# Turning units in pairs in the projection stage of a three-hop graph convolution

## The diff under test

From unit 11 on TensorE turns two units, one after the other, and then projects two; before that it goes on as it was, one at a time. x has six places instead of four; the two new ones are the halves of place 4 of A. Statistics are taken four units ahead instead of three. The tile of A that is loaded first goes to place 5 and the second to place 4, and so for the two tiles that follow them in these places; the second tile is loaded behind unit 28 instead of unit 27.

```diff
 A_SLOT = [
-    4, 5, 6, 7, 8, 0, 1, 2, 3, 4, 5, 6, 7, 8, ...
+    5, 4, 6, 7, 8, 0, 1, 2, 3, 5, 4, 6, 7, 8, ...
-XIN = 4
+XIN = 6
+ALONE = 10
-FIRST_LOADS = {16: 0, 27: 1, 29: 2, 30: 3}
+FIRST_LOADS = {16: 0, 28: 1, 29: 2, 30: 3}
-        x_in = [x_more[:, :], r_sum[:, 1, :], r_sum[:, 2, :], r_sum[:, 3, :]]
+        x_in = [x_more[:, :], r_sum[:, 1, :], r_sum[:, 2, :], r_sum[:, 3, :],
+                a_raw[:, YOUT, 0:W], a_raw[:, YOUT, W:2 * W]]
@@ wait_slot, on SyncE
+                elif slot == YOUT:
+                    sp.wait_ge(turned, UNITS - 2)
@@ TensorE
             for u in range(2, UNITS):
-                if u + 1 < UNITS:
+                if u < ALONE:
                     turn(u + 1)
+                elif u % 2 == 0:
+                    for v in range(u + 1, min(u + 3, UNITS)):
+                        turn(v)
                 project(u)
@@ VectorE
-                if u + 3 < UNITS:
+                if u == ALONE - 4:
                     stats(u + 3)
+                ahead = u + 3 if u < ALONE - 4 else u + 4
+                if ahead < UNITS:
+                    stats(ahead)
```

## The computation

```python
# x: (8, 2048, 128), adj: (2048, 2048), weight: (128, 128, 7), all float32
h = jnp.maximum(_layernorm(x, axis=-1), 0.0)
# _chebyshev(adj, h, 3): carry = adj @ carry, three times, each result kept
parts = [h[..., None], _chebyshev(adj, h, 3), _chebyshev(adj, h, 3)]
x_all = jnp.concatenate(parts, axis=3)
y = jnp.einsum('bnik,iok->bno', x_all, weight)
return x + y
```

## Baseline

| | |
|---|---|
| median of 3 runs | 967.77 us (965.08 to 968.04) |
| profiled execution | 966.15 us, span 964.4 us |
| TensorE busy | 956.9 us, 99% of the span |
| VectorE, ScalarE, GpSimd busy | 781.0, 630.6, 616.6 us |
| granted TensorE clock | 1.0 throughout |
| DMA moved | 181.70 MB |

### Profiler output for the unedited kernel

One profiled execution on the slowest core, in us unless ns is written; L12 is line 12 of the kernel. 1 busy time (PEld: TensorE's weight loads), 2 busy tenths in 40 slices (PEclk: granted clock), 3 DMA queues, 4 the chain that ended last, 5 costly groups with the idle time before them and its releaser, 6 DMA issues.

```text
span 964.4 us, 13451 instructions
## 1 busy us (share of the span) xinstructions
PE 956.9 (99%) x4272; PEld 789.7 (82%) x4272; DVE 781.0 (81%) x1315; ACT 630.6 (65%) x1071; POOL 616.6 (64%) x418
## 2 busy tenths in 40 slices
PE   8999999999999999999999999999999999999998
PEld 7888888888888888788888888888888888888887
DVE  7889698878878887887779779887897678879875
ACT  6899887876777776656565555656555565655552
POOL 3344599989999989733566286666865472293340
PEclk9999999999999999999999999999999999999999
DMA  7999977847644775942343226656542324224433
GB/s 203 285 264 287 276 283 281 319 157 262 251 168 148 285 263 195 368 177 88 109 153 120 99 88 217 211 185 246 183 159 90 106 88 153 88 98 172 151 126 132
DMA packets 58023, 181.70 MB, mean 188 GB/s; under 512 B 5984, under 2 KB 6240, under 8 KB 55392
## 3 DMA queue, kind: packets, MB, share of 16 engines
q1 hardware_dynamic: 48736, 155.67, 48.2%
q10 hardware_dynamic: 9216, 25.17, 6.7%
HBM read 136.77 MB, written 44.04 MB: 187 GB/s over the span
## 4 chain that ended last, share of the span: by engine, by line
PE 87%; POOL 4%; DMA 4%; issue 2%; DVE 1%; ACT 1%; SPq 0%; POOLq 0%; ACTq 0%; DVEq 0%
PE ps_proj L888 26%; PE ps_proj L890 26%; PE ps_proj L889 26%; PE ps_proj L812 3%; PE ps_proj L810 3%; PE ps_proj L811 3%; POOL a_raw L730 2%; POOL r_sum L756 2%; DMA u_blocks<-panels 2%; PE ps_turn L793 1%; DMA a_raw<-panels 1%; DMA a_sums<-a_raw 1%; PE ps_proj L832 1%; DVE u_blocks L1163 0%; DMA u_blocks<-weight 0%
## 5 line engine op out<-in xcount | busy, mean ns | idle before, releaser
L888 PE MATMUL ps_proj<-r_ring,a_hi 128*128 128x512 f32 x1248 | 486.0, 389 | 1.2 <-DVE a_lo L1126 1.1
L889 PE MATMUL ps_proj<-r_ring,a_hi 128*128 128x512 f32 x1248 | 485.5, 389 | 0.0
L890 PE MATMUL ps_proj<-r_ring,a_lo 128*128 128x512 f32 x1248 | 485.5, 389 | 0.0
L1163 DVE TENSOR_TENSOR u_blocks<-u_blocks,ps_proj 128x512 f32<-128x512 f32 x468 | 307.2, 684 | 113.7 <-PE ps_proj L890 113.2
L966 ACT ACTIVATE a_hi<-a_raw 128x1024 fp32r<-128x1024 f32 x139 | 147.6, 1062 | 266.3 <-PE ps_proj L890 265.5
L756 POOL TENSOR_TENSOR r_sum<-u_blocks 128x512 f32<-128x512 f32 x172 | 236.6, 1394 | 106.8 <-ACT r_ring L1003 106.3
L888 PEld LDWEIGHTS ps_proj<-r_ring,a_hi 128*128 128x128 f32 x1248 | 234.2, 188 | 51.4 <-DVE a_lo L1126 1.9
L890 PEld LDWEIGHTS ps_proj<-r_ring,a_lo 128*128 128x128 f32 x1248 | 234.2, 188 | 49.0
L889 PEld LDWEIGHTS ps_proj<-r_ring,a_hi 128*128 128x128 f32 x1248 | 234.2, 188 | 48.4
L1141 DVE TENSOR_TENSOR r_ring<-ps_turn,r_ring 128x512 fp32r<-128x512 f32 x308 | 197.8, 682 | 4.5 <-ACT r_ring L1003 4.5
L1126 DVE TENSOR_TENSOR a_lo<-a_raw,a_hi 128x1024 fp32r<-128x1024 f32 x105 | 140.7, 1340 | 21.9 <-ACT a_hi L966 21.9
(11 more groups left out here) (56 smaller groups left out, 585.4 us busy)
## 6 DMA issues: line engine op xcount, KB each, us to landing
a_raw<-panels SPq DMA_DIRECT2D x98, 512.0 KB, 3.5
a_raw<-a_sums SPq DMA_DIRECT2D x64, 512.0 KB, 3.3
y_spill<-a_raw SPq DMA_DIRECT2D x32, 512.0 KB, 4.4
u_blocks<-y_spill SPq DMA_DIRECT2D x16, 1024.0 KB, 6.7
u_blocks<-panels SPq DMA_DIRECT2D x30, 512.0 KB, 5.5
a_sums<-a_raw ACTq DMA_DIRECT2D x22, 512.0 KB, 4.4
a_raw<-x_units SPq DMA_DIRECT2D x32, 256.0 KB, 3.8
out<-u_blocks ACTq DMA_DIRECT2D x32, 256.0 KB, 2.3
```

Of the source, the lines that this page charges most:

```text
L888: nc.tensor.matmul(bank, hi, u_lo, start=j == 0 and not more, stop=False, skip_group_check=more)
L889: nc.tensor.matmul(bank, hi, u_hi, start=False, stop=False, skip_group_check=more)
L890: last = nc.tensor.matmul(bank, lo, u_hi, start=False, stop=j == QB - 1, skip_group_check=more)
L1163: last = nc.vector.tensor_tensor(to, to, ps_hop[e % QB], ALU.add if into[b] > 0 else ALU.subtract)
```

## A guess before measuring

TensorE was taken to set the pace in the first 110 us. Pairs gain 0 to 0.7 us, three waits cost 1.5 us: about +1 us, so 968.5 us, range 965.8 to 971.5, within 0.3% with 0.74.

## Measured

About level: a run takes 0.29% more time than it did.

The changed kernel takes 968.38 us (median of 22 runs), the kernel before 965.45 us over as many, with its first three runs among them. The ratio is 1.0029, with a 95% interval from 1.0023 to 1.0036: about 2.9 us slower. The changed kernel's times lie in two groups, 14 of them from 967.9 to 968.6 us and 8 from 969.7 to 970.9, those of the kernel before in one spread from 964.9 to 968.0, and the profiled execution of the changed kernel (970.46 us, span 968.7 us) is of its longer ones: against the profile before (966.15 us, span 964.4 us) it lost about 1.5 us in the first ten matmuls of the projection, which ran at a lower clock, so the distance of the two spans is more than the change's.

The account below looks back on a forecast made before the run.

Parts of the forecast that it names:

- The mechanism: Turning in pairs on TensorE: hardly any switch saved, and waits for units centred too late; about +1 us, 0.1%.
- The main cause: GpSimd's sums for the first right sides stand between two centrings; TensorE waits 0.5 us at units 22, 24 and 26.
- The gain of the pairs: TensorE's switch between turning and projecting: ten pairs save 0 to 0.7 us in all, at most 0.07 us a pair.
- the size of the loss: TensorE's waits for units 22, 24 and 26: 0.5 us each, 1.5 us in all, before the pairs' gain.
- what the other engines and the moved loads would add behind the waits: Other engines' lag loses some gain again, no size given; exchanged tiles only alter which place a load fills.
- the prediction's working: Unit 22: low part ends 70.31 us, sum and centring 72.64; TensorE, done with unit 21 at 72.19, waits 0.5 us.
- the prediction's worst case: Strongest way to slower: three waits grow to 1.1 us each, second tile's later load crowds the next two; 972 us.

## Review

### Why the prediction was right, and where its sum was wrong

**What the prediction said.** A time of 968.5 us, within 0.3% of the kernel before and about 1 us slower than the median of three runs that was known then (967.77). The changed kernel takes 968.38. The mechanism was right and the change stayed within 0.3%, if barely (ratio 1.0029). That the time itself was met to 0.1 us is luck: the change is 2.9 us, not 1, and the kernel before, measured oftener, takes 965.45.

**The main cause, as foreseen.** Most of the 2.9 us is lost in three waits of TensorE, 2.0 us in all, for units that GpSimd has not yet centred (its subtraction of the mean). The prediction held that GpSimd's sums for the first right-hand sides would stand between two centrings, and that TensorE, turning in pairs, would wait for the centring at units 22, 24 and 26. It does. With the four sums moved one place later in GpSimd's order, and nothing else, the kernel took 966.17 us instead of 968.38; with the pairs undone and all the rest of the change kept it took 966.06. So about 2 of the 2.9 us (2.2 and 2.3 by these medians, 1.9 and 1.8 by the ratios to the kernel before) hang on pairs and sums together. The chain of one round is: ScalarE and VectorE split the first right side during unit 18, the next sum may overwrite its source only then, the centring of unit 22 stands behind that sum, and the turning of unit 22 is now wanted before unit 20 is projected, not before unit 21. The Trainium skill, "TensorE: Matmul & The Clock Gate", section "Architectural detail: the array is 16× 32×32, not 1× 128×128", says that each of GpSimd's cores works strictly in the order of its queue. The traces agree: the centring began at 73.48 us behind the sum of 72.23, and at 69.88 with the sum moved behind it.

**The gain of the pairs, rightly sized at next to nothing.** Forecast were at most 0.07 us a pair, since four transposes in a row are 0.109 us apart and next to nothing is lost around them. Measured: eight transposes take 0.44 us more than four, and from unit 11 to unit 21 five pairs gain 0.26 us, 0.05 each. The Trainium skill's page "TensorE: Matmul & The Clock Gate", section "LDWEIGHTS (loading the stationary operand)", gives a load time that is an estimated 107 ns for 128 columns. The 109 ns between transposes are near it, but the traces record their loads, which overlap, with a mean of 140 ns each, and no run shows that the load sets the distance.

**The step that failed: the size of the loss.** The prediction put 0.5 us for each of three waits, 1.5 us in all, less up to 0.7 of gain; what the other engines and the moved loads would add behind the waits stood at nothing. The table lays the kernel before beside the changed kernel with x of units 4 and 5 loaded after the first turning; that edit left the time as it was (968.48 us), and its profiled execution has the clock that the kernel before had.

| place on TensorE | before, us | changed, us | later by |
|---|---|---|---|
| turning of unit 11 | 39.72 | 39.76 | 0.04 |
| unit 21, the last before the waits | 71.75 | 71.53 | -0.22 |
| unit 23 | 78.16 | 78.68 | 0.52 |
| unit 25 | 84.55 | 85.55 | 1.00 |
| unit 27, behind the last wait | 90.95 | 92.72 | 1.77 |
| unit 31 | 103.83 | 105.42 | 1.59 |
| first matmul of the hops | 109.80 | 111.81 | 2.01 |
| third step, its 7th matmul | 122.28 | 125.15 | 2.87 |
| behind the step at 390 us | 389.54 | 392.17 | 2.63 |
| span | 964.4 | 967.0 | 2.6 |

Three things are in it that the sum lacked.

- The three waits cost 0.74, 0.48 and 0.77 us, 1.99 in all. At unit 22 the prediction's working gave 0.45 us: it let VectorE's low part end 1.44 us before unit 21 is turned, as in the kernel before, and the sum and the turning follow at once. In the changed kernel's profile the low part ends 1.25 us before (72.15 against 73.40), the sum starts 0.08 us behind it, and the turning 0.06 us behind the centring. The profile's own waits, 0.58, 0.29 and 0.60 us, are shorter because a wait is counted from the modelled end of the transposes before it, 0.16 us behind the point at which the next could have started: in the changed kernel's profile unit 21 is turned at 73.40, the next could follow at 73.84, and it starts at 74.58.
- At the end of the stage 0.42 us more are lost, with the sums moved even 0.50, and so the pairs' gain is gone. There ScalarE works without a pause from 99.55 to 108.3 us. Its timeline with the sums moved:

```profile
100.28 1.06 ACT L973 ACTIVATE a_hi<-u_blocks 128x1024 fp32r<-128x1024 f32 x1
101.22 0.47 ACT L951 ACTIVATE a_raw<-ps_proj,rstd 128x256 f32<-128x256 f32 x1
...
102.65 0.63 ACT L933 ACTIVATE r_ring<-ps_turn 128x512 fp32r<-128x512 f32 x1
```

The split of the first tile of A (L973) lies among the scalings, and the high part of unit 30 (L933) starts at 102.65 us, where the kernel before had it at 102.57. TensorE comes 0.48 us earlier to the turning of unit 31 and must wait for unit 30's high part, and for the low part that VectorE makes from it, before it projects: the turning is at 103.35 and the next matmul only at 104.06. With one unit at a time and all the rest of the change kept this wait is not there (103.73 and 104.08), and the hops begin at 109.66 us, a little before the pairs' 109.82: the loss comes with the pairs.

```profile
103.35 0.60 PE L797 MATMUL ps_turn<-ident,r_sum 128*128 128x128 f32 x4
104.06 0.50 PE L814 MATMUL ps_proj<-r_ring 128*128 128x512 f32 x1
```

- Another 0.86 us go in the third step of the hops. It is there without the pairs as well, so they do not make it; what points to the exchanged tiles and their loads are the times below. The sum put these at nothing; only the prediction's worst case named the later load as crowding the next two. The second tile of A is asked for at 103.23 us where it was 99.02, right before the third, and GpSimd's first sum of tiles starts at 111.96 where it was 111.18 (both with the sums moved, whose hops start at 109.82). TensorE then waits there:

```profile
121.27 0.50 PE L892 MATMUL ps_proj<-r_ring,a_hi 128*128 128x512 f32 x1 [0.41 <-DVE a_lo L1133]
```

With one unit at a time it waits there too:

```profile
121.21 0.50 PE L892 MATMUL ps_proj<-r_ring,a_hi 128*128 128x512 f32 x1 [0.51 <-DVE a_lo L1130]
```

That the later load alone makes it was not tried. With the sums moved this loss is given back near 390 us, where the kernel before waits and that kernel does not; both end at a span of 964.4 us. In the kernel of the table only 0.24 us come back, for it waits there as well; the sum of tiles in front of that wait, which GpSimd begins when a tile lands, began at 383.79 us in the kernel before, at 383.38 with the sums moved and at 386.42 here. Why the tile came so late was not found. The matmul in the kernel before, and in that of the table:

```profile
389.54 0.50 PE L888 MATMUL ps_proj<-r_ring,a_hi 128*128 128x512 f32 x1 [0.72 <-DVE a_lo L1126]
392.17 0.50 PE L892 MATMUL ps_proj<-r_ring,a_hi 128*128 128x512 f32 x1 [0.37 <-DVE a_lo L1133]
```

**The start.** The two more loads of x in front were left out of the sum. In the profile of the changed kernel the first projection starts 0.37 us late, and with the fallen clock its unit 1 comes 1.9 us late. The delay is not shown to be the loads': with them in front the first projection started at 6.96 us with the sums moved and at 6.79 with one unit at a time, against 6.85 in the kernel before. Loading them later left the time at 968.48 us, so the start is not the cause of the change.

### What to carry to other kernels

A batch that takes a step earlier takes everything in front of it earlier as well: follow the last input of the batch's second half through the queues of all engines, and see what unrelated work stands before it in their order. Here four small sums, harmless as long as units were turned one by one, cost about 2 us of 968 once they were turned in pairs, and moving them one place gave that back. And before two phases are batched to save the switch between them, measure the switch by the distances of starts on either side; here it was 0.05 us.

### What the runs showed of the hardware

The first projections have two paces. In four of the six profiled executions the first ten matmuls of 512 columns take about 2.6 us; in the changed kernel's they take 4.08, with the granted clock at 0.50, and with the sums moved and x of units 4 and 5 loaded later 4.41, with a mean duration of 619 ns instead of the 407 of the kernel before, though there the record of the clock shows 1.00 in every window. TensorE's idle time ahead of them was 1.58 us in the first case and 0.67 in the second, against 0.79 to 1.09 in the four others, so its length alone does not decide it. What does stays open. These two executions took 2.1 us longer than the medians of their kernels, the other four at most 0.7:

```profile
6.72 4.41 PE L836 MATMUL ps_proj<-r_ring 128*128 128x512 f32 x10 [0.67 <-ACT r_ring L1023]
```
